# The last two tiles of an interaction tower: order of exponentials, copies, poolings, fetches and dense layers

## What was changed

In ScalarE's step for tile 126 the exponentials keep their places, and the four copies for tile 125 move behind them: one after the third, one after the fourth and two after the fifth. VectorE takes tile 126's reciprocal between the second and third normalisation of tile 125, in the step before that in which it was taken. TensorE's first three poolings of tile 125 and of tile 126 come behind the last sums of the next tile, instead of between its arguments. Of the six pieces fetched to first-layer buffers at the end of loop turn 126, two stay there and four come a turn later. The second half of the second dense layer over the first 448 rows goes one step later, behind the sums of the first interaction layer, and the third dense layer one step later still. Three waits are added for the new order: the reads back wait until the copy before has been made, the reciprocal until the one before has been written out, and the first sums of a tile until the reciprocal before has been taken.

```diff
--- before.py
+++ after.py
@@ -286,6 +286,7 @@
                 sp.wait_ge(inv_out, 16 * (m + 1))
                 for b in range(GROUPS):
                     again = bass.AP(there.tensor, there.offset + 2 * G1 * b, [[2 * GROUPS * G1, KH], [0, FB], [1, 2 * G1]])
+                    need(sp, spread1, GROUPS * (m - 1) + b + 1)
                     sp.dma_start(inv_bc[:, b, :], again).then_inc(inv_in[b], 16)
 
             def pieces_by(n):
@@ -313,7 +314,9 @@
                     sp.dma_start(w1[0:HG, :, :], dram["w1"][0:4 * HG, :].rearrange("(c p) n -> p c n", p=HG)).then_inc(mlp_in, 16)
                     sp.dma_start(w1[HG:HG + DENSE, 0, :], dram["w1"][4 * HG:4 * HG + DENSE, :]).then_inc(mlp_in, 16)
                     sp.dma_start(w2, dram["w2"].rearrange("(c p) n -> p c n", p=P)).then_inc(mlp_in, 16)
-                    fetch_last(len(early_homes), len(early_homes + first_layer_homes))
+                    fetch_last(len(early_homes), len(early_homes) + 2)
+                if n == TILES - 1:
+                    fetch_last(len(early_homes) + 2, len(early_homes + first_layer_homes))
                 for k in range(fetched, min(ringed, pieces_by(n) + CW1_RING)):
                     fetch_cw1(k)
                 fetched = min(ringed, pieces_by(n) + CW1_RING)
@@ -500,11 +503,15 @@
                     need(dve, wd_ready, o)
                     dve.tensor_reduce(top_d[:, :, :], wd[o % 2][:, :, :, :], X, ALU.max).then_inc(wd_top, 1)
 
+            def invert(m):
+                dve.wait_ge(sum1_done, m + 1)
+                need(dve, inv_out, 16 * m)
+                dve.reciprocal(inv1[:, :], sum_ps).then_inc(inv1_ready, 1)
+
             def step(n):
                 prev = tile(n - 1)
-                if prev:
-                    dve.wait_ge(sum1_done, n)
-                    dve.reciprocal(inv1[:, :], sum_ps).then_inc(inv1_ready, 1)
+                if prev and n != TILES - 1:
+                    invert(n - 1)
                 if tile(n + 3):
                     m = n + 3
                     dve.wait_ge(exp0_ready, m + 1)
@@ -523,6 +530,8 @@
                 prepare(n)
                 if prev:
                     for b in range(GROUPS):
+                        if n == TILES - 2 and b == 2:
+                            invert(n)
                         normalise(n - 1, b)
                 q = n % BLOCK_TILES - EMB_STEP
                 if tile(n) and 0 <= q < EMB_PARTS and n // BLOCK_TILES + 1 < BLOCKS:
@@ -588,16 +597,18 @@
                     act.copy(pooled[:, :, :], pooled_view[:, :, 0:G1]).then_inc(pooled_copied, 1)
                 if n == TILES + 1:
                     relu_h2(0, 0, EARLY)
-                    relu_h2(1, 0, EARLY)
+                late = n == TILES - 2
                 if here:
                     exp1(n, 0)
-                if prev:
+                if prev and not late:
                     spread(n - 1, 0)
                 if k is not None:
                     copy_z(k)
+                if n == TILES + 2:
+                    relu_h2(1, 0, EARLY)
                 if here:
                     exp1(n, 1)
-                if prev:
+                if prev and not late:
                     spread(n - 1, 1)
                 if tile(n + 2):
                     m = n + 2
@@ -611,15 +622,17 @@
                         need(act, z1_done, PIECES * (m // OCT - 1))
                     dst = stage[m // OCT % 2][:, :, :, GROUPS * (m % OCT):GROUPS * (m % OCT + 1)]
                     act.copy(dst[:, :, 0:K, :], pt_ps[:, :, 0, :].rearrange("p c (f b) -> p c f b", b=GROUPS)).then_inc(pooled_kept, 1)
-                    late = pt_ps[:, :, 1, :]
-                    late = bass.AP(late.tensor, late.offset, [late.ap[0], late.ap[1], [K + 1, GROUPS], [GROUPS, FB]])
-                    act.copy(dst[:, :, K:F, :].rearrange("p c f b -> p c b f"), late).then_inc(pooled_kept, 1)
+                    others = pt_ps[:, :, 1, :]
+                    others = bass.AP(others.tensor, others.offset, [others.ap[0], others.ap[1], [K + 1, GROUPS], [GROUPS, FB]])
+                    act.copy(dst[:, :, K:F, :].rearrange("p c f b -> p c b f"), others).then_inc(pooled_kept, 1)
                 if n == TILES:
                     relu_h1(0, 0, EARLY)
                     relu_h1(1, 0, EARLY)
                 if here:
                     exp1(n, 2)
-                if prev:
+                if late:
+                    spread(n - 1, 0)
+                elif prev:
                     spread(n - 1, 2)
                 if n == TILES:
                     relu_h1(2, 0, EARLY)
@@ -627,12 +640,17 @@
                     keep_z(k)
                 if here:
                     exp1(n, 3)
-                if prev:
+                if late:
+                    spread(n - 1, 1)
+                elif prev:
                     spread(n - 1, 3)
                 if n == TILES:
                     relu_h1(3, 0, EARLY)
                 if here:
                     exp1(n, 4)
+                if late:
+                    spread(n - 1, 2)
+                    spread(n - 1, 3)
                 if tile(n + 1):
                     m = n + 1
                     act.wait_ge(r1_spread, 2 * (m + 1))
@@ -728,6 +746,7 @@
                 pe.wait_ge(exp1_ready, NI * m + i + 1)
                 if i == 0:
                     pe.wait_ge(res_copied, min(m + 3, TILES))
+                    need(pe, inv1_ready, m)
                 for h in range(2):
                     for b in range(GROUPS):
                         last = pe.matmul(sum_ps[b * K:(b + 1) * K, :], sel_w[:, h, :],
@@ -857,13 +876,14 @@
                 if n == TILES + 1:
                     pe.wait_ge(h1_ready, H1 // P)
                     mlp_h2(0, 0, EARLY)
-                    mlp_h2(1, 0, EARLY)
-                if n == TILES + 2:
+                if n == TILES + 3:
                     pe.wait_ge(h2_ready, H2 // P)
                     pe.wait_ge(inv1_ready, TILES)
                     mlp_y(0, EARLY)
                 if k is not None:
                     z0_sum(k)
+                if n == TILES + 2:
+                    mlp_h2(1, 0, EARLY)
                 z1_at(0)
                 if here:
                     args1(n, 0)
@@ -886,7 +906,7 @@
                     pe.wait_ge(z_kept, z_kept_before(OCTS))
                     mlp_h1(0, 0, EARLY)
                     mlp_h1(1, 0, EARLY)
-                if prev:
+                if prev and n not in (TILES - 2, TILES - 1):
                     pool1(n - 1, 0)
                 if n == TILES:
                     mlp_h1(2, 0, EARLY)
@@ -894,19 +914,22 @@
                 if here:
                     args1(n, 3)
                     sums(n, 1)
-                if prev:
+                if prev and n not in (TILES - 2, TILES - 1):
                     pool1(n - 1, 1)
                 z1_at(2)
                 if n == TILES:
                     mlp_h1(3, 0, EARLY)
                 if here:
                     args1(n, 4)
-                if prev:
+                if prev and n not in (TILES - 2, TILES - 1):
                     pool1(n - 1, 2)
                 if here:
                     sums(n, 2)
                     sums(n, 3)
                     sums(n, 4)
+                if n in (TILES - 2, TILES - 1):
+                    for b in range(GROUPS - 1):
+                        pool1(n - 1, b)
                 z1_at(3)
 
             turn_v(0)
```

## What the kernel has to compute

```python
def _cin(inputs, params):                       # inputs: B x 40 x 32 (fields, K)
    res = inputs
    outs = []
    for wq, wk, wv, cw in params:               # two layers, 200 outputs each
        x0_wk = inputs * wk
        x0_wv = inputs * wv
        xi_wq = res * wq
        phi = jnp.einsum('bfk,bgk->bkfg', x0_wk, xi_wq)
        alpha = jax.nn.softmax(phi, axis=2)     # over the 40 fields f
        x = alpha * jnp.transpose(x0_wv, (0, 2, 1))[:, :, :, None]
        out = jnp.einsum('bkc,cj->bjk', x.reshape(Bb, Kk, -1), cw[0])
        outs.append(out)
        res = out
    return jnp.concatenate(outs, axis=1).sum(axis=-1)

z = _cin(e, layers)
h = jnp.concatenate([z, dense_ctx], axis=1)
h = jnp.maximum(h @ W_top1 + b_top1, 0.0)       # 416 x 512
h = jnp.maximum(h @ W_top2 + b_top2, 0.0)       # 512 x 256
y = h @ W_top3                                  # 256 x 1
```

## Baseline

| | |
|---|---|
| time, median of 3 runs | 2715.19 us (2708.16 to 2716.65) |
| profiled execution | 2714.87 us, span 2713.1 us |
| mean granted TensorE clock | 0.992 of full speed |
| busy: PE / DVE / ACT / POOL | 95% / 74% / 67% / 71% |
| exponential, one part of five of a tile (L558 ACT) | 1507 ns |
| normalisation, one of four of a tile (L454 DVE) | 2237 ns |
| copy of the spread reciprocal (L565 ACT) | 497 ns |
| reciprocal (L507 DVE) | 1408 ns |
| inv_bc<-inverse, issue to landing (median) | 3.2 us |

### Profiler output for the unedited kernel

How to read it: one execution, slowest core, us unless ns; L and a number is a source line. 1 busy time by engine, 2 the same in 40 slices (tenths; PEclk the granted TensorE clock), 3 DMA queues, 4 the chain that set the end, 5 groups by cost and what they waited for, 6 DMA issues and landing times.

```text
span 2713.1 us, 87131 instructions
## 1 busy us (share of the span) xinstructions
PE 2576.8 (95%) x39316; PEld 1964.6 (72%) x39316; DVE 2012.0 (74%) x1714; ACT 1830.4 (67%) x2141; POOL 1920.8 (71%) x984
## 2 busy tenths in 40 slices
PE   0699999999999999999999999999999999999988
PEld 0577777777777777777777777777777777777765
DVE  0487878777777877878777787877877787787752
ACT  0377777777767777777767767677676777767652
POOL 7878778676778878766768888776776767766620
PEclk9899999999999999999999999999999999999998
DMA  1012233332333333323233333232322323223242
GB/s 36 19 55 58 64 87 92 91 94 81 89 91 88 96 87 88 95 87 93 86 86 90 89 99 88 80 97 87 93 85 82 93 82 102 86 86 104 85 133 96
DMA packets 136287, 231.77 MB, mean 85 GB/s; under 512 B 16635, under 2 KB 103483, under 8 KB 135916
## 3 DMA queue, kind: packets, MB, share of 16 engines
q1 hardware_dynamic: 130796, 223.56, 27.8%
q0 software_dynamic: 5120, 2.63, 0.7%
HBM read 213.02 MB, written 13.11 MB: 83 GB/s over the span
## 4 chain that ended last, share of the span: by engine, by line
PE 82%; DMA 5%; ACT 5%; DVE 3%; POOL 3%; issue 1%; ACTq 0%; POOLq 0%
PE wide L722 19%; PE bank_r L706 19%; PE bank_r L733 16%; PE bank_q L746 12%; PE wide L697 6%; PE bank_z L783 4%; ACT e L558 4%; DMA inverse<-inv 3%; DMA inv_bc<-inverse 3%; PE bank_q L754 2%; DVE e L454 2%; PE bank_q L763 2%; POOL rows L343 1%; DVE inv L507 1%; ACT x0t L584 1%
## 5 line engine op out<-in xcount | busy, mean ns | idle before, releaser
L454 DVE TENSOR_TENSOR e<-e,bank_i 128x2000 f32<-128x2000 f32 x512 | 1145.5, 2237 | 421.9 <-ACT bank_i L565 421.2
L558 ACT ACTIVATE e<-wide 128x1600 f32<-128x1600 f32 x640 | 964.6, 1507 | 293.0 <-PE wide L722 289.4
L722 PE MATMUL wide<-xr,diag 32*128 32x200 f32 x10240 | 616.5, 354 | 36.3 <-ACT e L558 17.7
L706 PE MATMUL bank_r<-cw,x0t 128*128 128x200 f32 x3328 | 636.6, 343 | 3.3 <-ACT x0t L584 3.3
L706 PEld LDWEIGHTS bank_r<-cw,x0t 128*128 128x128 f32 x3328 | 558.2, 191 | 64.4 <-issue 60.3
L722 PEld LDWEIGHTS wide<-xr,diag 32*128 32x128 f32 x10240 | 421.7, 185 | 222.7 <-issue 114.0
L733 PE MATMUL bank_r<-e,consts 128*32 128x200 f32 x10240 | 511.2, 335 | 6.0 <-ACT res L606 5.4
L565 ACT COPY bank_i<-inv_bc 128x400 f32<-128x400 f32 x512 | 254.5, 497 | 333.6 <-DMA inv_bc<-inverse 177.5
L357 POOL TENSOR_TENSOR diag<-wd,consts 128x1280 f32<-128x1280 f32 x128 | 307.2, 2400 | 223.6 <-PE wide L722 223.1
L390 POOL TENSOR_TENSOR x_pad<-x_pad,ways 128x1600 f32<-128x1600 f32 x128 | 462.5, 3613 | 1.5 <-DVE x_pad L515 1.5
L746 PE MATMUL bank_q<-e,vsel 128*32 128x200 f32 x8192 | 448.5, 337 | 2.4 <-ACT stage L616 2.4
(11 more groups left out here) (77 smaller groups left out, 1769.4 us busy)
## 6 DMA issues: line engine op xcount, KB each, us to landing
inv_bc<-inverse SPq DMA_DIRECT2D x512, 200.0 KB, 3.2
cw<-in_cw SPq DMA_DIRECT2D x303, 312.5 KB
inverse<-inv SPq DMA_DIRECT2D x128, 100.0 KB
rows<-in_tbl,ids_sb POOLq DMA_INDIRECT x160, 2.5
e<-in_cw SPq DMA_DIRECT2D x6, 312.5 KB
x_pad<-in_cw SPq DMA_DIRECT2D x4, 312.5 KB
cw<-in_cw SPq DMA_DIRECT2D x1, 1200.0 KB
cw<-in_w SPq DMA_DIRECT2D x1, 800.0 KB
```

What stands on the lines that cost most here:

```text
L454: dve.tensor_tensor(part, part, inv_ps.unsqueeze(1).to_broadcast([P, NI, 2 * G1]), ALU.mult).then_inc(norm1_ready, 1)
L558: act.activation(e1[n % 2][:, :, i, :], wide[:, :, 0:2 * G1], ACT.Exp).then_inc(exp1_ready, 1)
L706: last = pe.matmul(res_ps, x0t[:, c, :], cw0[:, c, :], start=c == 0, stop=c == TCHUNKS - 1)
L722: last = pe.matmul(wide[:, b, h * G1:(h + 1) * G1], diag[at_b, h, i, :, :].rearrange("p k f -> p (k f)"), xr[n % 2][at_b, h, :], start=Tru ...
```

## Timing with the edit

About level: a run takes 0.3% less time than it did.

| | before | after |
|---|---|---|
| time, median of 20 runs each | 2713.28 us (2708.13 to 2718.81) | 2706.00 us (2699.09 to 2709.34) |
| profiled execution, span | 2714.87, 2713.1 us | 2704.97, 2703.2 us |
| first reciprocal of the tail (tile 125) | 2613.88 | 2610.76 |
| from there to the end of the span ("tail") | 99.22 us | 92.44 us |

The ratio of the times is 0.997, with a 95% interval from 0.9963 to 0.9977: 6.2 to 10.0 us, near 8 us by the ratio and 7.3 us by the medians. Of the 9.9 us between the two traces, 3.1 us lie ahead of tile 125's reciprocal, where the order of the work is the same; 6.8 us lie in the tail.

A forecast was written before the change was run, and what follows sets the result against it. TensorE limits the whole span (95% busy), but the change acts on the last hundred microseconds, where each tile's chain goes through DRAM. Terms 5.3 + 2.4 + 1.0 = 8.7 us, less 1 us for half clock: 2707.5 us, range 2701 to 2713.

The forecast's parts named there:

- the queue clears near 2635.5 and the reads land near 2638.5: Tile 126's trip to DRAM: with four pieces put off, 2.6 MB ahead of the write clear near 2635.5, reads land near 2638.5.
- the old rate: Fetch queue ahead of tile 126's write: the 2.6 MB were assumed to move as fast as before the change, clearing near 2635.5.
- tile 126's reciprocal ends at 2630.3 instead of 2635.5, and this buys time: Tile 126's exponentials ahead of tile 125's copies: sums end near 2628.9, reciprocal near 2630.3, not 2635.5.
- tile 127's reciprocal comes 7.7 us sooner: Last tile: arguments start near 2637.2, exponentials then run unheld, reciprocal starts near 2651.1 instead of 2658.76.
- gave back 1 us: Deduction from the 8.7 us sum for TensorE at half clock after its gaps (16 arguments 1.72 us against 0.96).
- the first dense layer starts 5.3 us sooner, and the 2.4 us wait behind it goes: After tile 127's reciprocal: tile 126's poolings in the open limit the earlier start to 5.3 us; TensorE's 2.40 us wait goes.
- the divided second dense layer gives 1 us: Second dense layer in two places covers the copies before and after the fold, about 1 us.
- The way to the other side: Tile 126's or 127's trip queues 6 us or more, late poolings run half-rate: about 2717 us, not faster; slower given 0.03.

## Review

### Why the prediction was right, and where its steps missed

The change forecast at 2707.5 us (2701 to 2713) measured 2706.0 us; the gain by the ratio is 8 us (6.2 to 10.0), forecast was 7.7 us against a time before of 2715.19 us, with the odds near even on either side of 0.3%, which is where it fell.

**The main cause.** It is the division of the fetches, the one cause that both the times and the traces show; by the times it is worth about half of the gain. The write of tile 126's reciprocal to DRAM stands in a queue behind fetches of weights, and the change has four of them (1.3 MB) issued after it. With only this division the kernel took 2708.15 us against 2711.95 us before, ratio 0.9985 (interval 0.9976 to 0.9994, about 4.1 us), the write took 2.94 us instead of 6.61 us, and the stretch from tile 125's reciprocal to tile 127's shrank from 44.9 to 40.7 us. With everything but the division the write took 12.32 us and the same stretch stayed at 44.8 us. Over all traces the write landed 28.3 to 29.9 us after tile 125's reciprocal in the five with the fetches together, with the early reciprocal or without, and 22.9 to 25.1 us after it in the six with them divided. As long as fetches are ahead of it, an earlier issue buys nothing: in the changed kernel it was issued 16.9 us after tile 125's reciprocal, took 8.09 us and landed at 25.0 us; with the reciprocal put back late it was issued at 22.6 us, when the DMA share had fallen to 0.15, took 2.55 us and landed at 25.1 us. Before and after the change it landed 2.2 and 2.7 us after the DMA share fell from some 0.63 to 0.15. The Trainium skill ("DMA: Bandwidth & Descriptors", Queues, rings and completion order) says that each DMA engine takes the descriptors of a ring in order, though a later one may finish its write first; the traces agree with the order, by 12.32 us for a write issued among the fetches against 2.55 us for one issued behind them. The Trainium skill also says, on the same page (Why a DMA increments its semaphore by 16 and not by 1), that a transfer over 100 partitions runs on 10 of the 16 engines; the share of 0.62 to 0.65 while pieces of 100 partitions were fetched, close to 10/16, agrees.

**Step: the queue clears near 2635.5 and the reads land near 2638.5.** The clock times came out, 2635.7 and 2638.6, but by luck: the second trace was 3.1 us ahead at tile 125's reciprocal. Counted from that reciprocal, 21.6 and 24.6 us were forecast, and the write landed at 25.0 us, the reads at 27.8 us. So the landing came 3.3 us sooner than before, where the forecast had about 6.6 us. The assumption that failed is the old rate: from the first of these fetches to the landing of the write the DMA engines moved 211 GB/s before and 178 GB/s after. Part of it are the last 2 to 3 us with hardly any fetches, which fewer fetches don't shorten; why the rest ran slower is open. It cost little, as the arguments of tile 127 were late too: its first exponential ended at the moment at which the first read landed.

**Step: tile 126's reciprocal ends at 2630.3 instead of 2635.5, and this buys time.** The reciprocal came 4.8 us sooner (5.2 were forecast), but it isn't what buys: put back late it cost 0.2 us at the landing of its write, and the time was 7.1 us below before, against 8.1 us, which the intervals don't tell apart. With the new order alone nothing is gained in the trace up to the first copy that waits for the reads. Behind that copy the order does gain: from it to tile 127's reciprocal it took 13.4 us before, 13.3 us with the division alone, 11.6 us with the new order alone and 11.5 us with the change. The whole stretch between the two reciprocals is 40.7 us with the division alone and 39.4 us with the change, but 42.4 us with the change and its waits only in the last two tiles, where the granted clock was 0.80 against 0.96. So the clock weighs as much here as the order: before the change the 16 argument matmuls behind the long wait took 1.72 us, after it 0.96 us.

**Step: tile 127's reciprocal comes 7.7 us sooner.** This term was mis-sized; it measured 5.5 us (44.9 to 39.4 us after tile 125's). The arguments of tile 127 were put 23.3 us after tile 125's reciprocal and started 25.2 us after it. From there on the exponentials ran as forecast (14.2 us to the reciprocal, 13.9 were reckoned), so the miss lies ahead of the arguments. The late poolings wait for normalisations, 2.27 and 1.97 us, and then the granted clock was 0.50 between 2633 and 2635.7, the lower of the two levels, 1.2 GHz: three groups that take 0.88, 0.86 and 0.53 us at full clock took 1.42, 1.58 and 0.91 us. From the start of the first of them to the arguments it is 3.3 us, where it was 1.8 us before. The forecast gave back 1 us for this over all; it cost 1.5 us in this place alone. The Trainium skill ("TensorE: Matmul & The Clock Gate", Part 1: The HAM clock gate) has the throttled state as the default and activity as what releases it; the trace, with the fall behind the waits, agrees.

**Step: the first dense layer starts 5.3 us sooner, and the 2.4 us wait behind it goes.** Measured 3.4 us and 2.1 us; the first term was mis-sized by what the reciprocal ahead of it lacked. The two are one: with tile 126's poolings put back between the arguments of tile 127, the dense layer started 2.0 us sooner after tile 127's reciprocal, the wait was again 2.24 us, and the next pooling started at the same place (10.8 us after that reciprocal, 10.9 with the change).

**Step: the divided second dense layer gives 1 us.** About 0.7 us by the traces of the changed kernel with the layer in two places and in one, once the slower clock of the second is taken off; the times (8.1 and 7.1 us below before, each within some 2 us) can't show it.

**The sum.** Terms measured in this trace: 3.4 + 2.1 + about 0.7 = 6.2 us, and 0.5 us more because the last dense layer ran 4.33 us instead of 4.87 us, a matter of the clock: together 6.7 of the 6.8 us in the tail (from tile 125's reciprocal to the end of the span, 99.2 us before and 92.4 us after). Forecast were 8.7 us less 1. The forecast 7.7 us fits the measured time (7.3 us by the medians, 8 us by the ratio) better than it fits the tail; what the time has beyond the tail is not from a term of the prediction, and that part of the agreement is luck.

**The way to the other side.** The prediction's strongest rival was that the trip of tile 126 or 127 queues for 6 us or more and the late poolings run at half rate, and that this eats the gain. Both came true for tile 126, 8.09 us and a clock of 0.50, and the gain stood: the write landed 3.3 us sooner all the same, since fewer fetches were ahead of it, and the half rate cost 1.5 us. Tile 127's write took 2.54 us.

**What stays open.** By the times the division is worth 4.1 us (1.6 to 6.5), the new order alone 4.9 us (2.7 to 7.3) and both together 8.1 us; so they add up within the intervals, and the order counts for no less than the division. By the traces the new order, alone and with the dense layer divided, left the tail nearly as it was (100.9 and 98.8 us, against 99.2 and 100.7 us for two executions of the kernel before). Three waits that the change adds in every tile could have made the rest, but alone they gave 1.6 us (-0.8 to 4.1), and the change without them in all but the last tiles was as fast as with them (ratio 0.997 both times). Whether the order's 4.9 us come from tails that two single traces don't show, from the stretch ahead of tile 125, or in part from chance, these runs don't settle.

### What to carry to other kernels

A small transfer that something waits for lands when the queue ahead of it is empty: compare the issue and the landing, and the DMA share between them, before moving the work that feeds it. Where a late issue and an early one land together, what counts is the queue ahead: an earlier issue only waits longer, and a later one costs nothing until the queue is empty. And when work is moved so that an engine is freed, ask what it then waits for: 2 us of poolings moved out of the open came back as a 2 us wait for the next trip. For a gain of 0.3% compare the traces from a common event close to the change, not from the start of the span, and take each stretch with its granted clock.

### What the runs showed of the hardware

The same program, in two executions, took 2331.9 and 2328.4 us from tile 8's reciprocal to tile 125's. Over the eleven traces much of the difference sits in a few steps: the step from the first tile's reciprocal to the second's took 18.95 to 18.98 us in four kernels and 20.58 to 20.63 us in the other seven, the step to tile 80's between 19.7 and 20.9 us, and the step to tile 123's between 20.6 and 23.7 us. And half clock may fall on a stretch or miss it: the 160 products of the last octet took 7.01 us in the kernel before and 8.69 us in two others, the granted clock of the second part being 0.91 in the one and 0.86 in the two. Why it fell there in these two was not tried.
